# Scans of a recurrence placed behind biased scores, ACT's copies and tanh placed later, and more filler products ahead of an attention loop

## The chip, the cores and the metric

The kernel runs on the 8 cores of one Trainium2 chip, one batch item to a core. The metric is device time in microseconds (us) of the slowest core. Each core has a matrix engine (PE, with its weight loads shown apart as PEld), a vector engine (DVE), a scalar engine (ACT), GpSimd (POOL) and a queue engine (SP) that issues most transfers. Every engine works through its own list of instructions in the order in which they were written; what one engine needs of another it waits for by a semaphore.

## The reference

The model is a decoder of two layers with layer norms ahead of every block, on x and a context of shape 8 x 256 x 128. The part that the change touches is the first layer:

```python
x = x + _L0_attn_ref(_layernorm(x), W, b, Wd)         # minGRU: gates, a scan over 256 tokens, output product Wd
x = x + _L0_xattn_ref(_layernorm(x), ctx, ctx, dist, ...)  # 16 heads of 8; scores - log(dist) * |scale|; softmax
x = x + _L0_ffn_ref(_layernorm(x), router_w, w1, w2)  # 8 experts, top 2, places limited over the whole batch
x = x + _L1_attn_ref(_layernorm(x), ...)              # gated linear attention, 16 heads
x = x + _L1_xattn_ref(_layernorm(x), ctx, ctx, ...)   # mLSTM, 4 heads
x = x + _L1_ffn_ref(_layernorm(x), Wg, W1, b1, W2, b2)  # 8 experts, top 2
```

The minGRU's recurrence is h_t = f_t h_(t-1) + i_t g(h~_t) in log space. The experts of the first mixture keep only a limited number of tokens, counted over all eight items, so a core must know the routing of every item.

## The kernel before

Each core therefore computes the recurrence and the cross attention of all eight items, one item after the other, and only the rest for its own item. An item is a **slot** (k = 0 to 7). A slot has 16 **units**, a unit being a pair of heads for one tile of 128 queries; there are 128 units (`ALL_UNITS`). For each unit the engines do, in this order: PE makes the scores into bank 3 or 4 (L1057), DVE adds the distance bias and takes the minimum in one instruction per head, two per unit (L1598, `mix` and `mneg`), ACT takes exp of each head (L801, `prob`), PE turns the weights (L1076, four transposes into bank 5 or 6), ACT or, for units 0 and 1 of a slot, DVE copies them out (L788, L1581, `pT`), and PE weighs the values for four units at once (L1098, bank 7). The turn runs 2 units behind the scores, the copy 3, the weighing 4. The scores of unit u wait until the biased scores of unit u - 2 are done, as they use the same bank:

```python
if unit >= 2:
    pe.wait_ge(s_biased.sem, unit - 1)
```

Around the units of slot k lie the other **lanes**, written as Python generators: the recurrence of a later slot (`rnn(k)`: norm, turns, gate products L938, tanh L725, a candidate L1433, the gate product L1528, two scans L1533, the rnn output L947 into bank 0, and the add of it to the residual, `x_in`, L1536), the projections of a later slot (`proj(k)`), the outcome of a finished slot (`outcome(k)`: ACT copies the weighed values from bank 7, L817, and PE multiplies them with the head weights, L1131, for the routing), the opening, and the experts of the first mixture for the core's own item (`first_moe`: up product L1180, tanh L837, `hid` L1729 on DVE, down product L1161, copy L842).

The order on each engine is set by numbers. A lane yields the time at which its next step is due, in slots (a unit is 1/16), and `together` always takes the lane with the smallest due time next; nothing is timed when the kernel runs. `unit_at(unit)` is unit/16; `rnn_at(k, step)` is k - 2.25 + step for slots from 3 on, so that a step number 1/16 larger comes one unit later; `proj_at`, `out_at` and `moe_at` are alike. For slot 1 the numbers are microseconds of the opening (`SECOND_RNN`, `SECOND_PROJ`), turned into slots by `open_at`. Within a lane the steps keep their order, and a step whose number is below the one ahead of it simply follows it. The steps of the change are, in the rnn lane, 0.61 (gate product), 0.01 and 0.5 (the two scans), 0.8 (the rnn output on PE) and 0.89 (the add x_in).

`keep_clock(n)` puts n products on zeros (L925) into PE's list, so that PE has work while it would wait. `copied_by_act(unit)` says whether ACT or DVE copies the turned weights of a unit.

After the eight slots come the ranks of the routing, the sum over the experts, the linear attention and the mLSTM, and the second mixture; the change doesn't touch them.

Of the kernel before, what the change touches and what calls it, by code (L numbers as in the profile page):

```python
# [37 lines left out]
UNITS = NT * (H // 2)  # L38
ALL_UNITS = SLOTS * UNITS
# [10 lines left out]
RNN_AHEAD = (None, None, -0.12)  # L50
PROJ_AHEAD = (None, -0.18, -0.08)

# [6 lines left out]

SECOND_PROJ = {0.05: 20.7, 0.07: 20.75, 0.14: 20.8, 0.01: 26.5, 0.35: 35.2, 0.44: 35.6, 0.56: 38.6}  # L60

TURN_LAG, COPY_LAG, WEIGH_LAG = 2, 3, 4

ACT_COPIES = (2, 3, 4, 5, 6, 7, 8, 9, 10, 11, 12, 13, 14, 15)


# [22 lines left out]
def copied_by_act(unit):  # L89
    return unit % UNITS in ACT_COPIES  # L90

# [27 lines left out]
def decoder(nc, a, out):  # L119
    with ExitStack() as ctx:  # L120
# [281 lines left out]
        def open_at(us):  # L402
            return (us - OPENING_US) / SLOT_US

        def rnn_at(k, step):
            if k == 1:
                return open_at(SECOND_RNN[round(step, 3)])
            return k - 2.25 + step - (RNN_AHEAD[k] if k < len(RNN_AHEAD) else 0)

# [300 lines left out]
        def _(act):  # L710
# [101 lines left out]
            def outcome(k):  # L812
                yield out_at(k, 0.02)
                act.wait_ge(pv_done.sem, pv_done.at(k, OCTETS))
                if k >= 1:
                    act.wait_ge(heads_psum.sem, k)
                nc.scalar.copy(value[:], bank[VALUE][:].rearrange("p (r t) -> p r t", r=2)).then_inc(value_ready.sem, 1)  # L817
                if k == 0:
                    yield out_at(k, 0.29)
                    act.wait_ge(attnT_psum.sem, 1)  # L820
                    nc.scalar.copy(attnT[:], bank[ROUTE][:, 0:S]).then_inc(attnT_ready.sem, 1)
# [8 lines left out]
            def first_moe():  # L830
                for e in range(NE):
                    for c2 in range(2):
                        yield moe_at(e, c2, 0.07)
                        act.wait_ge(up_psum[0].sem, 2 * e + c2 + 1)
# [79 lines left out]
        def _(pe):  # L914
# [44 lines left out]
            def opening():  # L959
# [38 lines left out]
                yield open_at(27.5)  # L998
                keep_clock(3, VALUE)
                yield open_at(29.8)  # L1000
# [38 lines left out]
            def attention():  # L1039
# [21 lines left out]
                def wait_copied(unit):  # L1061

                    k, u = divmod(unit, UNITS)
                    by_act = sum(copied_by_act(n) for n in range(u + 1))
                    if copied_by_act(unit):
                        pe.wait_ge(pT_act.sem, pT_act.at(k, by_act))
                    else:
                        pe.wait_ge(pT_dve.sem, pT_dve.at(k, u + 1 - by_act))
# [915 lines left out]
```

## Time and profile before

| what | us |
|---|---|
| median of 3 runs (341.99 to 348.0) | 347.52 |
| the profiled execution | 340.43 |
| its span on the slowest core (core 7) | 338.7 |
| spans of cores 0 to 7 | 338.3, 338.6, 332.5, 336.4, 335.1, 337.0, 338.5, 338.7 |

| engine, core 7 | busy us | share of the span |
|---|---|---|
| PE | 303.1 | 90% |
| ACT | 243.6 | 72% |
| DVE | 232.6 | 69% |
| POOL | 69.5 | 21% |

The span runs from the first instruction of a core to its last. In the rows below a time at the start of a line is microseconds from the start of that core's span, L is a line of the kernel before, and brackets at the end tell how long an engine was idle ahead of the instruction and what released it. A busy PE is a modelled value: matmuls overlap, so the distance from the start of one group to the start of the next says more than a group's own length. PEclk, or the clock, is the granted clock of PE as a share of full speed.

### The profile page before, as it was taken

To read this page: it belongs to the slowest core of one execution; us is meant where nothing else is said; L and a number is where in the kernel's file an instruction comes from. 1 tells how busy PE (TensorE), PEld (TensorE's weight loads), DVE (VectorE), ACT (ScalarE), POOL (GpSimd) and SP (SyncE) were. 2 spreads that over 40 slices of the span, in tenths; PEclk is the share of its full clock that TensorE was granted. 3 is DMA by queue.
4 is the path that set the end of the run, shared out by engine and by line. 5 is a ranking of instruction groups with operands and counts; after the bars stand their busy time and mean duration, and the time that the engine had idled before them with its cause. 6 is when DMAs were issued, how large, how long until landed. Compare 5 with 4: busy or idle time off the path is not lost.

```text
span 338.7 us, 8409 instructions; the slowest of 8 cores (332.5 to 338.7 us)
## 1 busy us (share of the span) xinstructions
PE 303.1 (90%) x2821; PEld 251.2 (74%) x2821; DVE 232.6 (69%) x973; ACT 243.6 (72%) x560; POOL 69.5 (21%) x95
## 2 busy tenths in 40 slices
PE   1887778999899999999999989999978998979996
PEld 1676557777778887878888867789857785857995
DVE  3567767689979979989969968667528584542112
ACT  1784696999899999989989989888862321314541
POOL 4133232052241250250250140000000230220000
PEclk9999997999999999999999999999999999987999
DMA  7745159439248128416015115931120000000000
GB/s 188 242 136 138 32 137 276 134 105 198 60 120 208 33 66 184 114 56 149 3 46 135 26 38 140 273 95 37 63 63 2 0 0 2 0 0 2 2 2 15
DMA packets 27003, 29.83 MB, mean 88 GB/s; under 512 B 2984, under 2 KB 21808, under 8 KB 25968
## 3 DMA queue, kind: packets, MB, share of 16 engines
q1 hardware_dynamic: 26960, 29.29, 32.6%
q8 instruction: 23, 0.38, 0.5%
q14 instruction: 20, 0.16, 0.2%
HBM read 24.95 MB, written 4.33 MB: 86 GB/s over the span
## 4 chain that ended last, share of the span: by engine, by line
PE 65%; DVE 10%; ACT 7%; issue 7%; DMA 6%; SPq 2%; POOL 2%; DVEq 0%; POOLq 0%; ACTq 0%
PE bank L1076 12%; PE bank L1161 8%; PE bank L1098 8%; PE bank L1057 6%; PE bank L1347 5%; PE bank L938 4%; PE bank L1180 4%; DMA kr<-bounce_k 3%; ACT prob L801 2%; PE bank L947 2%; ACT pT L788 2%; PE bank L930 2%; PE bank L1131 2%; DMA rnn_pack<-in_rnn_pack 2%; PE bank L925 1%
## 5 line engine op out<-in xcount | busy, mean ns | idle before, releaser
L801 ACT ACTIVATE prob<-mix,mneg 128x256 f32<-128x256 f32 x256 | 120.3, 511 | 10.1 <-DVE mneg L1598 10.0
L1598 DVE CUSTOM_DVE_ANT_0 mix<-bank,nb 128x256 f32<-128x256 f32 x256 | 97.1, 418 | 20.6 <-PE bank L1057 19.0
L1076 PE MATMUL bank<-rnn_pack,prob 128*128 128x128 f32 x512 | 79.0, 277 | 3.9 <-ACT pT L788 3.7
L1076 PEld LDWEIGHTS bank<-rnn_pack,prob 128*128 128x128 f32 x512 | 58.4, 141 | 14.7 <-issue 6.4
L788 ACT COPY pT<-bank 128x512 f32<-128x512 f32 x112 | 64.9, 580 | 6.2 <-PE bank L1076 6.2
L1057 PE MATMUL bank<-kr,qr 72*128 72x256 bf16 x256 | 49.4, 274 | 6.2 <-DVE mneg L1598 3.5
L1098 PE MATMUL bank<-pT,v_pad 128*32 128x128 f32 x1024 | 35.2, 279 | 3.4 <-ACT pT L788 3.1
L1098 PEld LDWEIGHTS bank<-pT,v_pad 128*32 128x32 f32 x1024 | 26.9, 111 | 12.0 <-ACT pT L788 7.0
L1057 PEld LDWEIGHTS bank<-kr,qr 72*128 72x128 bf16 x256 | 23.4, 99 | 15.5 <-DVE mneg L1598 6.9
L1161 PE MATMUL bank<-w_down,hid 128*128 128x128 f32 x256 | 31.1, 275 | 0.0
L1161 PEld LDWEIGHTS bank<-w_down,hid 128*128 128x128 f32 x256 | 30.2, 192 | 0.4
L925 PE MATMUL bank<-idle_zeros 128*128 128x256 f32 x120 | 28.8, 385 | 1.0 <-ACT y_exp L848 1.0
L938 PE MATMUL bank<-n_rnn_xnT,rnn_pack 128*128 128x256 f32 x96 | 28.6, 411 | 1.1 <-ACT n_rnn_xnT L717 1.1
L925 PEld LDWEIGHTS bank<-idle_zeros 128*128 128x128 f32 x120 | 21.9, 190 | 4.2 <-ACT y_exp L848 1.1
L907 ACT ACTIVATE hid<-bank,later_pack 128x256 f32<-128x256 f32 x32 | 13.4, 471 | 14.5 <-PE bank L1347 14.3
L725 ACT ACTIVATE mix<-bank,b_rnn_half 128x256 f32<-128x256 f32 x48 | 20.8, 476 | 3.3 <-PE bank L938 3.3
L1598 DVE DVE_READ_ACCUMULATOR2_ANT mneg<- 128x1 f32 x256 | 21.2, 83 | 0.0
L938 PEld LDWEIGHTS bank<-n_rnn_xnT,rnn_pack 128*128 128x128 f32 x96 | 17.3, 206 | 3.8 <-ACT n_rnn_xnT L717 1.7
L1877 DVE SCALAR_TENSOR_TENSOR x_e<-bank,gate,x_e 128x128 f32<-128x128 f32 x16 | 4.9, 346 | 20.2 <-PE bank L1161 20.2
L1347 PE MATMUL bank<-n_moe_xnT,w_up 128*128 128x256 f32 x64 | 18.0, 435 | 0.0
L642 POOL TENSOR_TENSOR mix<-mix,qk_p 128x512 f32<-128x512 f32 x7 | 8.1, 1160 | 45.0 <-DVE qk_p L1571 45.0
L1180 PE MATMUL bank<-n_moe_xnT,w_up 128*128 128x256 f32 x64 | 16.6, 381 | 0.6 <-DVE hid L1729 0.6
(269 smaller groups left out, 433.4 us busy)
## 6 DMA issues: line engine op xcount, KB each, us to landing
w_up<-in_w_up SPq DMA_DIRECT2D x8, 512.0 KB, 7.3
w_down<-in_w_down SPq DMA_DIRECT2D x8, 512.0 KB, 8.5
qr<-bounce_q SPq DMA_DIRECT2D x18, 192.0 KB
kr<-bounce_k SPq DMA_DIRECT2D x18, 192.0 KB
nb<-in_dist SPq DMA_DIRECT2D x8, 256.0 KB, 5.0
bounce_k<-qk_p SPq DMA_DIRECT2D x8, 192.0 KB, 2.5
bounce_q<-qk_p SPq DMA_DIRECT2D x7, 192.0 KB, 2.2
kr<-bounce_k SPq DMA_DIRECT2D x12, 96.0 KB
```

The costliest lines, as they stand in the source:

```text
L725: ins = nc.scalar.activation(dst[:, e], gate_bank(k, g)[:, e * S:(e + 1) * S], ACT.Tanh, bias=b_rnn_half[:, g * EH + e:g * EH + e + 1], sc ...
L788: nc.scalar.copy(pT[:, unit % PT_RING], bank[TURN + unit % 2][:]).then_inc(pT_act.sem, 1)
L801: last = nc.scalar.activation(prob[:, unit % PROB_RING, j], sc[:, unit % SC_RING, j], ACT.Exp, scale=-1.0, bias=mneg[:, k % 2, col:col + 1])
L925: nc.tensor.matmul(bank[idle][:, 0:S], idle_zeros[:, 0:P], idle_zeros[:], start=True, stop=True)
L938: ins = nc.tensor.matmul(gate_bank(k, g)[:, half(e)], w_rnn[:, c * P:(c + 1) * P], n_rnn.xnT[:], start=True, stop=True)
L1057: last = nc.tensor.matmul(bank[SCORE + unit % 2][:, half(j)], qr[:, k % 2, h, tok(qt)], kr[:, k % 2, h, :], start=True, stop=True)
L1076: last = nc.tensor.transpose(bank[TURN + unit % 2][:, tok(NT * j + kt)], prob[:, unit % PROB_RING, j, tok(kt)], ident[:])
L1098: last = nc.tensor.matmul(bank[VALUE][g * GROUP:(g + 1) * GROUP, to:to + P], window, pT[:, unit % PT_RING, tok(NT * j + kt)], start=first, ...
L1161: last = nc.tensor.matmul(to[:, tok(n)], hid[:, e % HID_RING, c, tok(n)], w_down[:, e, c], start=(c == 0), stop=(c == FC - 1))
L1180: last = nc.tensor.matmul(moe_bank(e, bank[RNN])[:, half(c)], w_up[:, e, f:f + P], n_moe.xnT[:], start=True, stop=True)
L1347: last = nc.tensor.matmul(bank[2 * (e % 2) + c2][:, half(c)], w_up[:, e, f:f + P], n_moe.xnT[:], start=True, stop=True)
L1598: last = nc.vector.tensor_tensor_reduce(sc[:, unit % SC_RING, j], bank[SCORE + unit % 2][:, j * S:(j + 1) * S], nb[:, k, qt], 1.0, BIG, AL ...
```

## The change

It has six parts, all of them numbers that set an order or a count.

1. `LATER_STEPS`: in slots 2 to 7 the gate product of the recurrence moves from step 0.61 to 0.78, the two scans from 0.01 and 0.5 to 0.82 and 0.86, the rnn output from 0.8 to 0.88 and the add from 0.89 to 0.93.
2. `outcome`: ACT's copy of the weighed values moves from 0.02 to 0.07 of a slot behind the last weighing.
3. `first_moe`: ACT's tanh of experts 5, 6 and 7 moves from step 0.07 to 0.10.
4. `LAST_ACT_COPIES`: in the last slot units 13 and 15 are copied by DVE in place of ACT; the count that PE waits for follows.
5. `PROJ_AHEAD[2]` goes from -0.08 to -0.12, so slot 2's projections come 0.04 of a slot later; `SECOND_PROJ` places the first turn of slot 1's second norm at 32.2 us of the opening.
6. The opening has 6 filler products in place of 3 ahead of the first scores.

```diff
--- before.py
+++ after.py
@@ -48,7 +48,7 @@
 EARLY_EXPERTS = 5
 
 RNN_AHEAD = (None, None, -0.12)
-PROJ_AHEAD = (None, -0.18, -0.08)
+PROJ_AHEAD = (None, -0.18, -0.12)
 
 OPENING_US, SLOT_US = 30.5, 27.0
 
@@ -57,11 +57,14 @@
               0.6: 19.2, 0.615: 19.6, 0.75: 22.2, 0.76: 22.7, 0.61: 23.2, 0.01: 23.9, 0.5: 24.6, 0.8: 25.7, 0.89: 26.9,
               0.99: 17.95, 0.97: 18.9}
 
-SECOND_PROJ = {0.05: 20.7, 0.07: 20.75, 0.14: 20.8, 0.01: 26.5, 0.35: 35.2, 0.44: 35.6, 0.56: 38.6}
+SECOND_PROJ = {0.21: 32.2, 0.05: 20.7, 0.07: 20.75, 0.14: 20.8, 0.01: 26.5, 0.35: 35.2, 0.44: 35.6, 0.56: 38.6}
+
+LATER_STEPS = {0.61: 0.78, 0.01: 0.82, 0.5: 0.86, 0.8: 0.88, 0.89: 0.93}
 
 TURN_LAG, COPY_LAG, WEIGH_LAG = 2, 3, 4
 
 ACT_COPIES = (2, 3, 4, 5, 6, 7, 8, 9, 10, 11, 12, 13, 14, 15)
+LAST_ACT_COPIES = (2, 3, 4, 5, 6, 7, 8, 9, 10, 11, 12, 14)
 
 
 HV = HD + 1
@@ -87,7 +90,7 @@
 
 
 def copied_by_act(unit):
-    return unit % UNITS in ACT_COPIES
+    return unit % UNITS in (LAST_ACT_COPIES if unit >= ALL_UNITS - UNITS else ACT_COPIES)
 
 
 def together(*lanes):
@@ -405,6 +408,7 @@
         def rnn_at(k, step):
             if k == 1:
                 return open_at(SECOND_RNN[round(step, 3)])
+            step = LATER_STEPS.get(round(step, 3), step)
             return k - 2.25 + step - (RNN_AHEAD[k] if k < len(RNN_AHEAD) else 0)
 
         def proj_at(k, step):
@@ -810,7 +814,7 @@
                         turned_copy(unit - COPY_LAG)
 
             def outcome(k):
-                yield out_at(k, 0.02)
+                yield out_at(k, 0.07)
                 act.wait_ge(pv_done.sem, pv_done.at(k, OCTETS))
                 if k >= 1:
                     act.wait_ge(heads_psum.sem, k)
@@ -830,7 +834,7 @@
             def first_moe():
                 for e in range(NE):
                     for c2 in range(2):
-                        yield moe_at(e, c2, 0.07)
+                        yield moe_at(e, c2, 0.07 if e < EARLY_EXPERTS else 0.10)
                         act.wait_ge(up_psum[0].sem, 2 * e + c2 + 1)
                         if e >= HID_RING:
                             act.wait_ge(down_psum[0].sem, e - HID_RING + 1)
@@ -996,7 +1000,7 @@
                     last = nc.tensor.matmul(bank[ROUTE][:, r * NE:(r + 1) * NE], to_spot[:, r], wowr[:], start=True, stop=True)
                 last.then_inc(fold_psum, 1)
                 yield open_at(27.5)
-                keep_clock(3, VALUE)
+                keep_clock(6, VALUE)
                 yield open_at(29.8)
                 keep_clock(2, VALUE)
 
@@ -1061,7 +1065,7 @@
                 def wait_copied(unit):
 
                     k, u = divmod(unit, UNITS)
-                    by_act = sum(copied_by_act(n) for n in range(u + 1))
+                    by_act = sum(copied_by_act(unit - n) for n in range(u + 1))
                     if copied_by_act(unit):
                         pe.wait_ge(pT_act.sem, pT_act.at(k, by_act))
                     else:
```


The instructions of POOL and SP keep their order. On the other three it changes at these places, among others.

PE, around the rnn output of slot 6 (slots 3, 4, 5 and 7 look the same). The scores are `bank<-kr,qr` into banks 3 and 4, the transposes `bank<-rnn_pack,prob`, the rnn output `bank0<-wd_rnn,mix`, an expert's up product `bank2<-n_moe_xnT,w_up`. Before:

```order
L1057 MATMUL bank3<-kr,qr 128x256 x2
L1076 MATMUL bank5<-rnn_pack,prob 128x128 x4
L947 MATMUL bank0<-wd_rnn,mix 128x128 x4
L1057 MATMUL bank4<-kr,qr 128x256 x2
L1076 MATMUL bank6<-rnn_pack,prob 128x128 x4
L1180 MATMUL bank2<-n_moe_xnT,w_up 128x256 x2
L1057 MATMUL bank3<-kr,qr 128x256 x2
L1076 MATMUL bank5<-rnn_pack,prob 128x128 x4
L1057 MATMUL bank4<-kr,qr 128x256 x2
```

After:

```order
L1061 MATMUL bank3<-kr,qr 128x256 x2
L1080 MATMUL bank5<-rnn_pack,prob 128x128 x4
L1061 MATMUL bank4<-kr,qr 128x256 x2
L1080 MATMUL bank6<-rnn_pack,prob 128x128 x4
L1184 MATMUL bank2<-n_moe_xnT,w_up 128x256 x2
L1061 MATMUL bank3<-kr,qr 128x256 x2
L951 MATMUL bank0<-wd_rnn,mix 128x128 x4
L1080 MATMUL bank5<-rnn_pack,prob 128x128 x4
L1061 MATMUL bank4<-kr,qr 128x256 x2
```

The rnn output has moved past the scores and the transposes of one unit, the up product of the expert and the scores of one more unit.

DVE, around the two scans of the same slot. The biased scores are `mix,mneg<-bank,nb`, with the read of their minimum in the row behind; the gate product is `mix<-mix 128x512`, the scans `mix<-mix 128x256 x2` (the same operation's name in this listing), the add `x_in<-bank0,x_in`, and `hid` belongs to an expert. Before:

```order
L1528 SCALAR_TENSOR_TENSOR mix<-mix 128x512
L1533 SCALAR_TENSOR_TENSOR mix<-mix 128x256 x2
L1598 ISA mix,mneg<-bank4,nb 128x256
L1598 ISA mneg 128x1
L1598 ISA mix,mneg<-bank4,nb 128x256
L1598 ISA mneg 128x1
L1729 SCALAR_TENSOR_TENSOR hid<-hid,bank2 128x512
L1598 ISA mix,mneg<-bank3,nb 128x256
L1598 ISA mneg 128x1
L1598 ISA mix,mneg<-bank3,nb 128x256
L1598 ISA mneg 128x1
L1536 TENSOR_TENSOR x_in<-bank0,x_in 128x256
```

After:

```order
L1532 SCALAR_TENSOR_TENSOR mix<-mix 128x512
L1602 ISA mix,mneg<-bank4,nb 128x256
L1602 ISA mneg 128x1
L1602 ISA mix,mneg<-bank4,nb 128x256
L1602 ISA mneg 128x1
L1537 SCALAR_TENSOR_TENSOR mix<-mix 128x256 x2
L1733 SCALAR_TENSOR_TENSOR hid<-hid,bank2 128x512
L1602 ISA mix,mneg<-bank3,nb 128x256
L1602 ISA mneg 128x1
L1602 ISA mix,mneg<-bank3,nb 128x256
L1602 ISA mneg 128x1
L1540 TENSOR_TENSOR x_in<-bank0,x_in 128x256
```

The two scans have moved past the two biased scores of one unit; the add keeps its place between the biased scores of two units. In slot 2 the two scans and the gate product stand apart, each with one or two biased scores between, and the rnn output comes straight ahead of the scores that were behind it before.

ACT, around the copy of the weighed values in slot 4 (`value<-bank`; tanh of the gates is `mix<-bank,b_rnn_half`). Before:

```order
L801 ACTIVATE prob<-mix,mneg 128x256
L725 ACTIVATE mix<-bank,b_rnn_half 128x256
L817 COPY value<-bank 128x512
L725 ACTIVATE mix<-bank,b_rnn_half 128x256
L801 ACTIVATE prob<-mix,mneg 128x256 x5
L788 COPY pT<-bank 128x512
L725 ACTIVATE mix<-bank,b_rnn_half 128x256 x2
```

After:

```order
L805 ACTIVATE prob<-mix,mneg 128x256
L729 ACTIVATE mix<-bank,b_rnn_half 128x256 x2
L805 ACTIVATE prob<-mix,mneg 128x256 x2
L821 COPY value<-bank 128x512
L805 ACTIVATE prob<-mix,mneg 128x256 x3
L792 COPY pT<-bank 128x512
```

The copy has moved past one tanh of the gates and two exps.

## Rows read from the trace of the kernel before

**Rows 1.** Spans and mean granted clock by core.
```profile
core 2: 332.5 us, clock 0.994
```

**Rows 2.** Busy time by stretch, core 7: us, PE, PEld, DVE, ACT, POOL, clock, DMA.
```profile
150.00:180.00 30.00, 29.82 (x320) 25.01 (x319) 26.29 (x116) 28.75 (x69) 10.09 (x13) 1.00 0.29 76
sum 150.00, PE 144.05 PEld 118.85 DVE 130.41 ACT 140.66 POOL 40.37; mean PE 28.81 PEld 23.77 DVE 26.08 ACT 28.13 POOL 8.07
```

**Rows 3.** Timeline of PE, core 7, 157 to 163 us: start, length, instruction.
```profile
157.75 1.13 PE L947 MATMUL bank<-wd_rnn,mix 128*128 128x128 f32 x8
...
158.94 0.60 PE L1076 MATMUL bank<-rnn_pack,prob 128*128 128x128 f32 x4
159.37 1.03 PE L1180 MATMUL bank<-n_moe_xnT,w_up 128*128 128x256 f32 x4
160.24 0.39 PE L1057 MATMUL bank<-kr,qr 72*128 72x256 bf16 x2
...
161.02 0.39 PE L1057 MATMUL bank<-kr,qr 72*128 72x256 bf16 x2
```

**Rows 4.** Timeline of DVE, core 7, 154 to 162 us.
```profile
156.33 1.27 DVE L1533 TENSOR_TENSOR_SCAN mix<-mix 128x256 f32<-128x256 f32 x2
...
158.19 0.68 DVE L1729 SCALAR_TENSOR_TENSOR hid<-hid,bank 128x512 f32<-128x512 f32 x1
...
159.47 0.42 DVE L1536 TENSOR_TENSOR x_in<-bank,x_in 128x256 f32<-128x256 f32 x1
```

**Rows 5.** Timeline of ACT, core 7, 157 to 162 us.
```profile
157.68 0.61 ACT L788 COPY pT<-bank 128x512 f32<-128x512 f32 x1
```

**Rows 6.** Timeline of all engines, core 7, 122.8 to 126.2 us.
```profile
122.83 0.59 ACT L817 COPY value<-bank 128x512 f32<-128x512 f32 x1 [0.51 <-PE bank L1098]
...
123.31 0.48 ACT L725 ACTIVATE mix<-bank,b_rnn_half 128x256 f32<-128x256 f32 x1
...
123.47 1.08 PE L1131 MATMUL bank<-spot_wowr,value 128*128 128x108 f32 x8
...
123.68 2.10 ACT L801 ACTIVATE prob<-mix,mneg 128x256 f32<-128x256 f32 x5
...
125.51 0.59 PE L938 MATMUL bank<-n_rnn_xnT,rnn_pack 128*128 128x256 f32 x2
...
126.15 0.48 ACT L725 ACTIVATE mix<-bank,b_rnn_half 128x256 f32<-128x256 f32 x1
```

**Rows 7.** Busy time by stretch, core 7, around the hole at 50 us.
```profile
50.00:52.00 2.00, 0.30 (x4) 0.07 (x3) 1.97 (x6) 0.83 (x3) 0.00 (x0) 1.00 0.70 168
52.00:54.00 2.00, 2.00 (x13) 1.99 (x14) 1.34 (x8) 2.00 (x5) 0.00 (x0) 0.68 0.89 193
54.00:56.00 2.00, 2.00 (x29) 1.45 (x31) 1.48 (x6) 1.40 (x4) 0.00 (x0) 0.50 1.00 311
```

**Rows 8.** Timeline of PE: fillers, first scores, first head product; core 0, then core 2.
```profile
28.55 1.46 PE L925 MATMUL bank<-idle_zeros 128*128 128x256 f32 x6
33.36 0.61 PE L1057 MATMUL bank<-kr,qr 72*128 72x256 bf16 x4 [3.35 <-DMA qr<-bounce_q]
...
72.64 1.08 PE L1131 MATMUL bank<-att_pack,value 128*128 128x108 f32 x8
...
31.08 0.61 PE L1057 MATMUL bank<-kr,qr 72*128 72x256 bf16 x4 [1.29 <-DMA qr<-bounce_q]
...
66.76 0.92 PE L1131 MATMUL bank<-att_pack,value 128*128 128x108 f32 x6
```

**Rows 9.** Groups of DVE by line, core 7: busy us, mean ns, idle before by releaser.
```profile
L1581 DVE COPY pT<-bank 128x512 f32<-128x512 f32 x16 | 11.0, 688 | 7.5 <-PE bank L1076 7.5
...
L1536 DVE TENSOR_TENSOR x_in<-bank,x_in 128x256 f32<-128x256 f32 x7 | 2.9, 420 | 1.1 <-PE bank L947 1.1
```

**Rows 10.** Waits of ACT, core 7, 60 to 210 us: us in total, times, longest.
```profile
ACT value L817 <- PE bank L1098: 3.6, 6, 0.9
...
ACT prob L801 <- DVE mneg L1598: 1.9, 6, 0.6
```

## The prediction

> **What bounds the kernel now.** I first read the spans by core [rows 1]. The page's core, core 7, needs 338.7 us, core 2 only 332.5, with the same program and a clock that stayed nearly full: so some 6 us of the slowest core's time are spells of half clock, and the program itself is worth about 332.5. The profiled execution took 340.43 us, 1.7 more than its span. My sum is made against that execution; it lies 2.0% below the median of the three runs shown (347.52) and 0.5% below the lowest of them (341.99). A measurement of this kernel can tell about 2% from no change, and I compare with executions that are as little disturbed as the profiled one.
>
> Then I read the busy time in the five stretches that hold the steady slots. Over 150 us PE was busy for 144.05, ACT for 140.66, DVE for 130.41 [rows 2]. PE has 5.95 us without work, 1.2 per slot; ACT has 1.9. A slot is thus a ring of three engines in which PE leads and ACT follows by 2%. Work that is moved within DVE costs nothing while PE's queue stays full; a wait that stops PE is paid nearly in full. So the question about each edit is whether PE's queue, in its new order, stands still anywhere.
>
> **The rnn step of a later slot (slots 3 to 7, five times).** Take the site at 155 to 161 us; the PE and DVE orders in the section on the change belong to it. Call the units by their score products: S(n), S(n+1), S(n+2), S(n+3), and B(u) the two biased scores of unit u on DVE. S(u+2) overwrites what B(u) reads, so it waits for B(u). Before, PE put the eight rnn output products between S(n) and S(n+1), at 157.75 [rows 3]; they ended near 158.88 and the residual add x_in on DVE, issued at 159.47 behind B(n), never waited [rows 4]. The change sends the two scans behind B(n-1), and the rnn output behind S(n+2). The add keeps its place: after B(n), before B(n+1).
>
> Now lay out the new order with the old durations.
> - DVE: from 156.33 it did the scans and then B(n-1), and came to hid at 158.19 [rows 4]. The new order does the same work with the two exchanged, so hid still starts near 158.19 and B(n) is still done by 159.5, as the start of x_in behind it shows. B(n-1) itself is ready 1.2 earlier. The scans end near 158.2, far ahead of the place where PE now wants them. So DVE loses nothing up to here.
> - PE: S(n+1) no longer has the rnn output ahead of it and can start where that stood, at 157.75 or before. The transposes of weights behind it wait for a copy on ACT that runs from 157.68 to 158.29 [rows 5], so they start at 158.33 in place of 158.94; 0.43 later the up product of an expert starts, and 0.87 later, at 159.63, S(n+2) (the pitches from 158.94 to 159.37 to 160.24) [rows 3]. It needs B(n), which is done by then. S(n+2) holds PE for at most the 0.39 of its row; the rnn output (1.13) begins between 159.85 and 160.0 and ends near 161.0.
> - DVE again: x_in waits for it, and starts at 161.05 in place of 159.47. DVE stands still for about 1.55 us between B(n) and x_in. B(n+1), behind it in DVE's order, is late by as much.
> - PE again: S(n+3), which started at 161.02 right after B(n+1), waits for B(n+1) and starts near 162.6. Behind it in PE's queue stand 32 products with the value columns and the next transposes, and ACT's exp of unit n+1 waits for the same B(n+1). All three engines are late by about 1.55.
>
> What is late next: everything in the slot, because PE has 1.2 us of idle per slot to take it up in, and part of that idle belongs to other waits. Bounds for one slot: 0.35 (all of PE's idle absorbs it) to 1.6 (none). I take 1.55, as the rows around the site show PE without a hole and the later waits of a slot shift with the ring. Five slots: **+7.75** (1.75 to 8.0).
>
> **ACT's value copy, 0.05 of a slot later.** Before, ACT stood for 0.51 us until the copy could start at 122.83, and the head products of PE began at 123.47, right behind it [rows 6]. Now a tanh (pitch 0.37, from 123.31 to 123.68) and two exps (five in a row took 2.10, a pitch of 0.40) are taken ahead of the copy. ACT is free for them from 122.32, so the copy starts near 123.4 and the head products near 124.0. ACT's wait of 0.5 is filled. On PE the head products stand ahead of the next transposes and of two gate products, whose end releases ACT's tanh; before, that tanh started at 126.15, 0.05 after the last gate product (125.51 and 0.60) [rows 6]. So the 0.5 is passed on to tanh wherever gates follow. Bounds: -0.5 (ACT's filled wait shortens the ring) to +0.5 per slot; I take +0.45, since PE leads. Five slots: **+2.25** (-2.5 to +2.5).
>
> **Slot 2 and the opening.** In slot 2 the scans come between single units in the new order too, but the rnn output comes directly before the first unit that waits for the add, so no new stall arises. Before, PE was busy for 0.30 of the 2 us from 50 to 52, at a clock of 1.00; then the granted clock went to 0.68 and 0.50, its lower level of 1.2 GHz, over the next 4 us [rows 7]; PE's next scores waited for biased scores that stood behind the scans (1.27 for the two, as in [rows 4]). With them ahead of the scans this hole should shrink. That clock spell cost core 7 0.32 x 2 + 0.50 x 2 = 1.6 us of full-speed work, the hole itself 1.7. The later norm turn and the projection's new place move work off this hole or into it; I bound slot 2 by -3.3 and 0.
>
> Six fillers take 1.46 us, so three more cost about 0.7 us of PE, where it stood idle until the query tile landed: 3.35 us on core 0 [rows 8]. Their cover is that wait; without it they would cost 0.7. What they could buy is the clock: from the first score to the first head product core 0 took 72.64 - 33.36 = 39.28 us, core 2 only 66.76 - 31.08 = 35.68 [rows 8]. So up to 3.6 on a core with an early spell of half clock. A hole of 2.65 remains of the 3.35, so I give this half its price at most. For the slowest core I put slot 2 and the opening together at **-1.9** (-6 to +0.7).
>
> **The end of attention.** Two copies of the last slot go from ACT (0.61 each [rows 5]) to DVE (0.69) [rows 9]: at most +0.2 in a chain of transposes, copies and weighing, at best -0.6, if ACT is late; I take +0.1. The later tanh of experts 5 to 7 lets an exp (0.40) or a copy go ahead, six times. Where ACT stood idle ahead of the tanh that is won, at most 0.4 x 6 = 2.4; where hid on DVE and the down product are waited for it is lost, as much at most. PE has other units queued there, so both lie beside its work, and I take 0. Together **+0.1** (-3.0 to +2.6).
>
> **Sum.** 340.4 + 7.75 + 2.25 - 1.9 + 0.1 = **348.6 us**, 2.4% slower than the profiled execution.
>
> **The rivals.**
> - *The ring absorbs it, or the clock pays for it.* The stall exists, but PE's own 1.2 us per slot takes up most of it, or the opening gives back its full 3.6 and slot 2 its 3.3. For it: the spread of 6 us between cores with one program. Against it: the late spells at 300 us and the holes that are left. 340.4 + 10.0 - 6 = 344.4, or 340.4 + 1.75 + 2.25 - 1.9 = 342.5: within 2%.
> - *Faster.* Biased scores go ahead of the scans, so that ACT's waits vanish: over the five steady slots it waited 3.6 us for the value copy and 1.9 for biased scores [rows 10]. With the clock's 1.9 and no new stall: 340.4 - 3.6 - 1.9 - 1.9 = 333. It decides if the rnn output ends before B(n) does, at 159.5: PE would have to reach it 1.5 us sooner than my layout says. Against it: the copy on ACT that ends at 158.29 comes before it, and 0.43 + 0.87 + 0.2 + 1.1 of PE's work stand between.
> - *The new stall costs clock as well.* Five holes of 1.3 us on PE per core; if each brings a spell like that from 52 on (1.6 us of work) [rows 7], 340.4 + 8.2 + 8 = 356.6. For it: the hole of 1.7 at 50 us did so. Against it: the steady slots around are far denser, and the granted clock was 1.00 in each of the five stretches [rows 2]. The Trainium skill, "TensorE: Matmul & The Clock Gate", section "HAM oscillation — how this bites in real kernels", says that pauses of PE between groups of matmuls let the clock fall and that the matmuls after a pause then run slow. By that rule alone the sum would be 356.6; by the rows of the steady slots it stays at 348.6. The trace agrees with the rule after the hole at 50 us.
> - *It does nothing.* The order differs in every slot, so this holds only if all of them hide in PE's idle time: 340 to 341; it goes with the first.
>
> **How the numbers follow.** The forecast (the stall at x_in, 345 to 352): 0.43. Absorbed, paid by the clock, or nothing: 0.29. Faster: 0.18. Stall with clock spells: 0.10. Slower by over 2% begins at 347.2, which the forecast's own range passes at a third, so slower is 0.29 + 0.10 = 0.39. Faster by over 2% begins at 333.6; the fast case lies about it, with 0.15 below and 0.03 above. Within 2% are 0.14 + 0.29 + 0.03 = 0.46. The range 336 to 355.5 leaves out the fast case below and the top of the last one.
>
> **What would show it.** Right: in slots 3 to 7 DVE idle before the x_in add, released by the rnn output, about 1.5 us each, 7 to 8 in all (before: 1.1 in the whole kernel, once [rows 9]), PE waiting for biased scores ahead of S(n+3), and slots of 28 to 29 us between head products. The value copy: ACT's wait for the weighed values gone and the head products 0.5 later against the scores around them. The clock: no or shorter half-clock spells before 60 us. Wrong: x_in without idle time before it, or slots no longer than before; then the stall was sized from a PE that is freer than its rows look.

## The result and the profile after

| what | before | after |
|---|---|---|
| median, us | 346.52 (341.99 to 348.0, 5 runs) | 353.71 (352.36 to 376.07, 5 runs) |
| ratio to before | | 1.031, 95% interval 1.026 to 1.036 |
| span of the slowest core, profiled | 338.7 | 351.6 |
| the same, by PE, ACT, DVE busy | 303.1, 243.6, 232.6 | 307.8, 243.2, 233.7 |

The changed kernel is 3.1% slower; with a span of 338.7 us that is 10.5 us. The ratio leaves out executions in which a die ran at a lower clock (such as 370.52 and 376.07 after), while the medians hold them, so it is not their quotient of 1.021. The forecast was 348.6 us, with a range up to 355.5 that holds 353.7. The sum pointed the right way and its main mechanism was right. It was 5 us short, and the largest single chance (0.46) had been given to "within 2%", which did not come.

PE's busy time hardly rose, so its waits did. Over the same 150 us as in [rows 2], the sums of the changed kernel (page's core, core 6; columns as there) are these:

```profile
sum 150.00, PE 135.31 PEld 111.44 DVE 124.74 ACT 131.59 POOL 38.51; mean PE 27.06 PEld 22.29 DVE 24.95 ACT 26.32 POOL 7.70
```

PE lost 8.7 us of work in 150, ACT 9.1 and DVE 5.7: all three stand, as a ring with one late member does. The waits of that stretch, by engine (us in total, times, longest), name it:

```profile
DVE x_in L1540 <- PE bank L951: 8.0, 5, 1.6
...
ACT prob L805 <- DVE mneg L1602: 14.1, 14, 2.5
ACT mix L729 <- PE bank L942: 2.5, 5, 0.5
...
PE bank L1061 <- DVE mneg L1602: 8.5, 9, 1.3
PE bank L1135 <- ACT value L821: 2.1, 5, 0.4
```

Line numbers are higher by 4. DVE's add x_in waits for PE's rnn output five times, 1.38 us in slot 3 and 1.65 in each of the other four; before, no such wait stood in these slots (the 1.1 us of [rows 9] belong to slot 2). ACT's wait for biased scores went from 1.9 to 14.1 us, and its 3.6 us of waiting for the value copy [rows 10] are gone. In their place PE waits for that copy (2.1 us), and ACT's tanh for the gate products (2.5 us).

The site that the prediction laid out lies at 165 to 173 us on core 6. First PE, then DVE, then ACT, with the waits in brackets:

```profile
167.15 0.38 PE L1061 MATMUL bank<-kr,qr 72*128 72x256 bf16 x2
168.03 0.63 PE L1080 MATMUL bank<-rnn_pack,prob 128*128 128x128 f32 x4 [0.50 <-ACT pT L792]
168.50 1.04 PE L1184 MATMUL bank<-n_moe_xnT,w_up 128*128 128x256 f32 x4
169.37 0.38 PE L1061 MATMUL bank<-kr,qr 72*128 72x256 bf16 x2
169.59 1.05 PE L951 MATMUL bank<-wd_rnn,mix 128*128 128x128 f32 x8
...
172.24 0.39 PE L1061 MATMUL bank<-kr,qr 72*128 72x256 bf16 x2 [1.15 <-DVE mneg L1602]
```

```profile
166.51 1.26 DVE L1537 TENSOR_TENSOR_SCAN mix<-mix 128x256 f32<-128x256 f32 x2
...
170.69 0.42 DVE L1540 TENSOR_TENSOR x_in<-bank,x_in 128x256 f32<-128x256 f32 x1 [1.65 <-PE bank L951]
```

```profile
172.22 0.51 ACT L805 ACTIVATE prob<-mix,mneg 128x256 f32<-128x256 f32 x1 [1.77 <-DVE mneg L1602]
```

The weighing ahead of the site started at 164.99 here and at 155.38 before, so 9.61 us are to be taken off. S(n+2) then stands at 159.76 (layout: 159.63), the rnn output at 159.98 (159.85 to 160.0), x_in at 161.08 (161.05) and S(n+3) at 162.63 (162.6).

**A measure that the clock doesn't disturb.** Spells of half clock fall on different cores in each execution, so a span mixes them with the program. The distance from a slot's first head product to the next slot's (the interval) does not have them, except where a spell falls into it. The starts are read from PE's timeline; the table gives the smallest distance over the eight cores of the profiled execution. On core 7 the first of these products started at 69.6 and the last group's last at 254.1 before; after, at 69.7 and 265.0. These are the rows (first and last start):

```profile
L1135 PE MATMUL bank<-spot_wowr,value x56: 215/277/360, 98.4 to 265.0; 128*128 128x108 f32 x28, 128*128 128x36 f32 x28
L1135 PE MATMUL bank<-att_pack,value x8: 215/277/360, 69.7 to 70.5; 128*128 128x108 f32 x4, 128*128 128x36 f32 x4
```

| kernel | slot 1 | 2 | 3 | 4 | 5 | 6 | 7 | sum | to before |
|---|---|---|---|---|---|---|---|---|---|
| before | 26.72 | 27.11 | 26.96 | 26.53 | 25.80 | 27.39 | 23.13 | 183.64 | |
| after | 28.66 | 28.72 | 29.09 | 28.67 | 27.45 | 27.72 | 24.09 | 194.40 | +10.76 |
| x1, output earlier | 27.92 | 27.33 | 27.69 | 27.26 | 26.05 | 27.74 | 24.10 | 188.09 | +4.45 |
| x2, no moved rnn steps | 27.31 | 27.12 | 27.48 | 27.06 | 25.84 | 27.72 | 24.09 | 186.62 | +2.98 |
| x3, scans only | 28.00 | 27.55 | 27.91 | 27.49 | 26.28 | 27.73 | 24.09 | 189.05 | +5.41 |
| x4, before with rnn steps | 28.67 | 28.73 | 28.57 | 28.14 | 27.41 | 27.39 | 23.13 | 192.04 | +8.40 |
| y1, before with value copy | 27.26 | 27.11 | 27.48 | 27.05 | 25.84 | 27.33 | 23.13 | 185.20 | +1.56 |
| y2, before with last copies | 26.72 | 27.12 | 26.95 | 26.52 | 25.79 | 27.38 | 23.35 | 183.83 | +0.19 |
| y3, before with later tanh | 26.72 | 27.11 | 26.96 | 26.53 | 25.79 | 26.99 | 24.66 | 184.76 | +1.12 |
| y4, before with the opening | 27.30 | 27.11 | 26.96 | 26.53 | 25.80 | 27.38 | 23.13 | 184.21 | +0.57 |
| z2, output later | 29.11 | 29.17 | 29.53 | 29.10 | 27.89 | 27.72 | 24.09 | 196.61 | +12.97 |
| z3, tanh of 5 and 6 | 26.73 | 27.11 | 26.96 | 26.52 | 25.79 | 27.00 | 24.15 | 184.26 | +0.62 |

The rnn step done in interval 1 belongs to slot 3, and so on to slot 7 in interval 5. The 10.76 us are about the whole of the slowdown. The first slot, from its first scores to its first head product, lies ahead of these intervals; without a spell of half clock it took 35.67 us before and 36.63 after.

### The profile page after: what moved, and what is told of

Same layout as the page of the kernel before. It is cut to its first block, busy times and chain, and to the rows that moved or that the text cites. A ratio compares the mean times of both kernels' runs of the same rounds, so it can differ in the third digit from the quotient of the medians.

```text
span 351.6 us, 8421 instructions; the slowest of 8 cores (347.2 to 351.6 us)
## 1 busy us (share of the span) xinstructions
PE 307.8 (88%) x2827; PEld 254.3 (72%) x2827; DVE 233.7 (66%) x975; ACT 243.2 (69%) x558; POOL 69.8 (20%) x95
## 4 chain that ended last, share of the span: by engine, by line
PE 52%; ACT 18%; DVE 13%; issue 12%; DMA 2%; POOL 1%; SPq 1%; DVEq 0%; POOLq 0%; ACTq 0%
PE bank L1080 9%; PE bank L1165 8%; ACT prob L805 7%; PE bank L1102 5%; PE bank L1351 4%; ACT pT L792 4%; PE bank L1061 4%; PE bank L942 3%; PE bank L1135 2%; PE bank L1184 2%; ACT mix L729 2%; DVE mix L1602 2%; PE bank L951 2%; PE bank L934 2%; DMA qr<-bounce_q 1%
## 5 line engine op out<-in xcount | busy, mean ns | idle before, releaser
L805 ACT ACTIVATE prob<-mix,mneg 128x256 f32<-128x256 f32 x256 | 122.0, 513 | 25.7 <-DVE mneg L1602 25.4
L1080 PE MATMUL bank<-rnn_pack,prob 128*128 128x128 f32 x512 | 80.9, 282 | 5.9 <-ACT pT L792 5.3
L1080 PEld LDWEIGHTS bank<-rnn_pack,prob 128*128 128x128 f32 x512 | 59.7, 144 | 18.3 <-ACT prob L805 8.8
L792 ACT COPY pT<-bank 128x512 f32<-128x512 f32 x110 | 63.8, 580 | 7.0 <-PE bank L1080 7.0
L1061 PE MATMUL bank<-kr,qr 72*128 72x256 bf16 x256 | 50.1, 278 | 10.5 <-DVE mneg L1602 8.8
L929 PE MATMUL bank<-idle_zeros 128*128 128x256 f32 x126 | 30.1, 385 | 1.0 <-ACT y_exp L852 1.0
L929 PEld LDWEIGHTS bank<-idle_zeros 128*128 128x128 f32 x126 | 23.1, 190 | 4.3 <-ACT y_exp L852 1.1
L1585 DVE COPY pT<-bank 128x512 f32<-128x512 f32 x18 | 12.4, 689 | 9.8 <-PE bank L1080 9.8
L600 POOL TENSOR_TENSOR n_att_rstd<-n_att_ve,mhalf 128x2 f32<-128x2 f32 x8 | 5.9, 732 | 61.6 <-DVE n_att_ve L1430 55.4
```

Source lines behind the costliest of these rows:

```text
L792: nc.scalar.copy(pT[:, unit % PT_RING], bank[TURN + unit % 2][:]).then_inc(pT_act.sem, 1)
L805: last = nc.scalar.activation(prob[:, unit % PROB_RING, j], sc[:, unit % SC_RING, j], ACT.Exp, scale=-1.0, bias=mneg[:, k % 2, col:col + 1])
L929: nc.tensor.matmul(bank[idle][:, 0:S], idle_zeros[:, 0:P], idle_zeros[:], start=True, stop=True)
L1061: last = nc.tensor.matmul(bank[SCORE + unit % 2][:, half(j)], qr[:, k % 2, h, tok(qt)], kr[:, k % 2, h, :], start=True, stop=True)
L1080: last = nc.tensor.transpose(bank[TURN + unit % 2][:, tok(NT * j + kt)], prob[:, unit % PROB_RING, j, tok(kt)], ident[:])
```

## The experiments

**x1: the rnn output earlier.** One number of the changed kernel:

```diff
-LATER_STEPS = {0.61: 0.78, 0.01: 0.82, 0.5: 0.86, 0.8: 0.88, 0.89: 0.93}
+LATER_STEPS = {0.61: 0.78, 0.01: 0.82, 0.5: 0.86, 0.8: 0.83, 0.89: 0.93}
```

> The changed kernel with one number put back: the rnn output of slots 2 to 7 at step 0.83 in place of 0.88, so that PE does it right behind S(n+1), ahead of the transposes, the up product and S(n+2). DVE keeps the changed order. Theory (the add x_in waits for an rnn output that stands behind S(n+2)): DVE's idle time before x_in falls from 11.3 us to under 2, slots 3 to 7 become 1.0 to 1.5 us shorter each, the whole 5 to 8 us shorter than the changed kernel, that is 1.0 to 2.0% slower than before. Rival (the scans behind the biased scores are the loss, wherever the output stands): no change against the changed kernel, 3% slower than before.

The ratio to before is 1.017 (1.009 to 1.025), and the intervals of slots 2 to 5 are 1.4 us shorter than after, slot 1's 0.74. The add's idle time in the whole kernel went from 11.3 to 1.5 us (row of DVE's groups); in 60 to 220 us PE waits for the scans instead (core 7):

```profile
L1540 DVE TENSOR_TENSOR x_in<-bank,x_in 128x256 f32<-128x256 f32 x7 | 3.0, 424 | 1.5 <-PE bank L951 1.3
```

```profile
PE bank L951 <- DVE mix L1537: 1.9, 5, 0.4
```

DVE's order is that of the changed kernel, with the scans behind the biased scores. So the place of the rnn output makes most of the loss; the place of the scans makes only what is left against x2, 0.2 per slot, and 0.6 in slot 1, in which the add still waits 0.65 us.

**x2: without the moved rnn steps.** In the changed kernel:

```diff
-LATER_STEPS = {0.61: 0.78, 0.01: 0.82, 0.5: 0.86, 0.8: 0.88, 0.89: 0.93}
+LATER_STEPS = {}
```

> The changed kernel without the moved rnn steps (scans, rnn output and add where they were); value copy, tanh, last copies, projections and fillers stay changed. Theory: what is left is the value copy (0.45 in each of five slots), about 1 us of the last slot and nothing in the opening: 1.0% slower than before (0.5 to 1.8%), head products 27.0 to 27.6 us apart in slots 1 to 5. Rival (the rnn steps cost nothing, the value copy and the last slot are the loss): still 3% slower than before.

The intervals are 7.78 us shorter than after (1.35, 1.60, 1.61, 1.61, 1.61): the rnn steps carry that much, and the other five edits the +2.98 that stays. The time does not follow: the ratio is 1.025 (1.017 to 1.033), about 8.6 us. See v1 to v3.

**x3: scans late, output and add as before.** In the changed kernel:

```diff
-LATER_STEPS = {0.61: 0.78, 0.01: 0.82, 0.5: 0.86, 0.8: 0.88, 0.89: 0.93}
+LATER_STEPS = {0.61: 0.78, 0.01: 0.82, 0.5: 0.86}
```

> The changed kernel with the rnn output and the add at their old steps 0.8 and 0.89 and only the gate product and the scans late. PE now reaches the rnn output ahead of S(n+1), at about 157.6 us of the site that was laid out, and waits there for scans that end near 158.2. Theory: no idle time before x_in; PE waits 0.4 to 0.7 us per slot for the scans instead; 2 to 4 us slower than without the moved steps, 3 to 6 us faster than the changed kernel, 1.3 to 2.2% slower than before. Rival (x_in's wait is not what costs): as slow as the changed kernel.

Ratio 1.022 (1.016 to 1.028); the intervals are 5.35 us shorter than after and 2.43 longer than in x2. PE waits for the scans as expected, 0.66 us each time on core 7:

```profile
PE bank L951 <- DVE mix L1537: 3.3, 5, 0.8
```

**x4: the kernel before with the moved rnn steps alone.**

```diff
-PROJ_AHEAD = (None, -0.18, -0.08)
+PROJ_AHEAD = (None, -0.18, -0.12)
+LATER_STEPS = {0.61: 0.78, 0.01: 0.82, 0.5: 0.86, 0.8: 0.88, 0.89: 0.93}
...
+            step = LATER_STEPS.get(round(step, 3), step)
```

> The kernel before with the moved rnn steps alone (and slot 2's projections 0.04 later, which these steps need). Theory: x_in waits about 1.6 us in five slots and 1.8 in slot 2, 8 to 10 us in all; 2.2 to 2.9% slower than before. Rival (value copy and last slot carry the loss): less than 1% slower.

Ratio 1.025 (1.018 to 1.032), intervals +8.40, each of slots 2 to 5 longer by 1.61. The wait is there again at its full size; slot 2, in which the prediction foresaw no stall, shows one too (second row, 28 to 60 us):

```profile
DVE x_in L1539 <- PE bank L950: 8.0, 5, 1.6
...
DVE x_in L1539 <- PE bank L950: 1.8, 1, 1.8
```

**z2: the output one group later still.** In the changed kernel:

```diff
-LATER_STEPS = {0.61: 0.78, 0.01: 0.82, 0.5: 0.86, 0.8: 0.88, 0.89: 0.93}
+LATER_STEPS = {0.61: 0.78, 0.01: 0.82, 0.5: 0.86, 0.8: 0.91, 0.89: 0.93}
```

> The changed kernel with the rnn output of slots 2 to 7 later by one more group, behind the transposes that follow S(n+2) (step 0.91 in place of 0.88). Theory (DVE stands before x_in until PE comes to the output, and the ring is late by the wait): x_in waits 0.4 to 0.5 us more in each of slots 3 to 7, 10 to 10.5 us in all in place of 8.0, and each interval between head products of slots 1 to 5 grows by 0.4 to 0.5, from 28.7 to 29.1. Rival (the wait is taken up by idle time of the ring): intervals as in the changed kernel within 0.1.

A single time, 361.07 us. The five intervals grew by 0.45, 0.45, 0.44, 0.43 and 0.44, as if the ring had no slack at all. The wait in 60 to 220 us on core 7, in which slot 2's wait of 2.4 us now falls too, then three stretches of core 5:

```profile
DVE x_in L1540 <- PE bank L951: 12.6, 6, 2.4
```

```profile
145.00:147.00 2.00, 0.41 (x4) 0.11 (x2) 1.78 (x8) 0.25 (x1) 0.00 (x0) 1.00 0.96 299
147.00:149.00 2.00, 2.00 (x39) 1.71 (x38) 2.00 (x11) 2.00 (x6) 0.79 (x2) 0.87 0.21 53
149.00:151.00 2.00, 2.00 (x9) 1.70 (x9) 1.12 (x8) 1.22 (x4) 1.31 (x2) 0.50 0.00 0
```

Each wait of slots 3 to 7 grew by 0.44, to 1.82 and 2.09. Here the hole on PE was also followed by half clock on four of the eight cores near 146 us, which made that interval 1.65 us longer on them, and near 60 to 64 us, behind slot 2's wait, on six. The equal holes of the other slots brought it on one core (at 204 us) or on none.

**y1: the value copy alone.** In the kernel before:

```diff
-                yield out_at(k, 0.02)
+                yield out_at(k, 0.07)
```

> The kernel before with the value copy alone moved by 0.05 of a slot. The prediction's term is 0.45 us in each of five slots, 2.25 in all. The interval between head products without the moved rnn steps was longer than before by 0.59, 0, 0.52, 0.53, 0.04 in slots 1 to 5. Theory (the copy alone makes these): the same five numbers, 1.7 us, plus up to 0.6 once, since the first head products come later too; span 1.5 to 2.5 us longer on a core with the same clock. Rival (the projections and fillers make part of them): 0 to 0.2 in slots 1, 3 and 4.

The intervals grew by 0.54, 0, 0.52, 0.52 and 0.04, and the sixth shrank by 0.06, 1.56 in all; the ratio is 1.004 (0.999 to 1.009). The waits in 60 to 220 us show who pays: PE waits for the copy, and the tanh of ACT for the gate products behind the head products.

```profile
PE bank L1131 <- ACT value L817: 2.1, 5, 0.4
...
ACT mix L725 <- PE bank L938: 2.4, 5, 0.5
```

**y2 and y3: the end of attention in two halves.** In the kernel before, first the last slot's copies alone (with the count that PE waits for), then the later tanh alone:

```diff
+LAST_ACT_COPIES = (2, 3, 4, 5, 6, 7, 8, 9, 10, 11, 12, 14)
...
-    return unit % UNITS in ACT_COPIES
+    return unit % UNITS in (LAST_ACT_COPIES if unit >= ALL_UNITS - UNITS else ACT_COPIES)
```

```diff
-                        yield moe_at(e, c2, 0.07)
+                        yield moe_at(e, c2, 0.07 if e < EARLY_EXPERTS else 0.10)
```

> The kernel before with the copies of units 13 and 15 of the last slot put from ACT to DVE alone. The prediction's term is 0.1 us. The last interval between head products was 23.13 us before and 24.10 in each kernel with the change's last slot. Theory (the copies make all of it, since a copy takes 0.69 on DVE and stands in a chain of transposes, copy and weighing): 24.1 us, the intervals before it as in the kernel before. Rival (the later tanh of the experts makes it): 23.1 to 23.3.

> The kernel before with the tanh of experts 5 to 7 alone later. The prediction's term is 0. The next to last interval between head products was 27.39 before and 27.73 in each kernel with the change's experts. Theory: the tanh makes 0.3 in that interval and 0 to 0.4 in the last one. Rival (the copies make the last one alone): the last interval stays at 23.13.

The copies make 0.22 in the last interval (ratio 0.996, 0.990 to 1.002), so the theory put on record for y2 fell. The tanh makes it: 0.40 is won in the sixth interval and 1.53 lost in the last (times 344.62 and 368.80, no ratio). Two rows of PE in y3, core 6, 232 to 258 us, show how: the down product of an expert now waits for `hid`, which waits for the tanh, and the scores and transposes of whole units stand behind it.

```profile
233.13 2.02 PE L1161 MATMUL bank<-w_down,hid 128*128 128x128 f32 x16 [0.79 <-DVE hid L1729]
242.13 2.02 PE L1161 MATMUL bank<-w_down,hid 128*128 128x128 f32 x16 [0.59 <-DVE hid L1729]
```

**z3: the later tanh for experts 5 and 6 only.** In the kernel before:

```diff
-                        yield moe_at(e, c2, 0.07)
+                        yield moe_at(e, c2, 0.10 if e in (5, 6) else 0.07)
```

> The kernel before with the later tanh for experts 5 and 6 only, not for 7. With all three the next to last interval was 27.00 (before 27.39) and the last one 24.66 (before 23.13). Theory (experts 5 and 6 lie beside full units and win where ACT waited, expert 7 lies on the path at the end of attention and loses): 27.0 and 23.1 to 23.4, 0.2 to 0.4 us won. Rival (expert 6's later hid and down product push into the last interval): 27.0 and over 24.

27.00 and 24.15 (one time, 342.77): the rival held. Experts 5 and 6 lose 1.0 us of the 1.5 already, so nothing is to be won with them.

**y4, z1, w1: the opening.** The opening's three edits alone, as in the change, then the kernel before with 14 and with 9 filler products:

```diff
-                keep_clock(3, VALUE)
+                keep_clock(14, VALUE)
```

> The kernel before with the opening's edits alone: 6 fillers in place of 3, slot 2's projections 0.04 of a slot later, the first turn of slot 1's second norm at 32.2 us. The prediction's term for opening and slot 2 is -1.9 us. Theory A (fillers hold the clock): early spells of half clock gone or halved on most cores, first slot 35.7 to 37 us on all, 0.5 to 1.5% faster. Theory B, which the changed kernel speaks for (five of its eight cores still had a spell near 35 us): spells come as before, first slot 35.7 to 41 us by the core, time within 0.7% of before.

> The kernel before with 14 filler products in place of 3 ahead of the first scores (3.0 us of PE in place of 0.65), enough to cover the stretch from 29.7 to 32.5 us. It asks whether the fillers can do what the prediction let them do at half. Theory A (the hole ahead of the first scores makes the early half-clock spells): no spell before 45 us on six or more of the cores, first slot 35.7 to 36.5 us there, 0.5 to 1.5% faster. Theory B (the sparse stretch from 32 to 38 us, behind the first scores, makes them): spells as often as before, first scores up to 1 us later, time within 0.7% of before.

> The kernel before with 9 filler products in place of 3 ahead of the first scores. A product of keep_clock runs as two instructions of 0.216 us, so 6 more products are 2.6 us of PE; the wait for the query tile that they stand in was 1.0 to 4.2 us long on the cores of these runs. Theory: with 14 products (4.8 us more) the spells at 33 to 39 us were gone but the fillers outlasted the wait by about 1.4 us; with 9 most cores still wait a little, first scores start as before, spells before 45 us come on four cores or fewer, and the time is 0 to 1.0% shorter than before. Rival: the spells only move (to 40 or 55 us), first slots are 37 us or more on most cores, and the time is within 0.4% of before.

The ratios are 1.004 (0.999 to 1.009), 1.007 (1.002 to 1.013) and 1.007 (1.002 to 1.012). With the change's 6 products a spell of half clock still began between 35 and 39 us on six of eight cores, and slot 1 became 0.58 longer. With 14 no spell began before 39 us, but the first scores came when the fillers ended, at 34.7 to 36.1 us, with no wait left; with 9 none began before 37 us. Spells then came between 37 and 41 or near 55 us, on four cores with 14 products and six with 9. So some moved, but others went away: half clock that began before 60 us adds up, over the eight cores, to 20 us with 14 products and 34 with 9, against 51 to 92 in the eight traces with 3 and 38 to 72 in the seven with 6. The time did not fall with it. PE's rows of core 4 (14 products) and core 0 (9 products):

```profile
29.28 6.21 PE L925 MATMUL bank<-idle_zeros 128*128 128x256 f32 x28
35.33 0.60 PE L1057 MATMUL bank<-kr,qr 72*128 72x256 bf16 x4
```

```profile
29.53 4.05 PE L925 MATMUL bank<-idle_zeros 128*128 128x256 f32 x18
33.78 0.61 PE L1057 MATMUL bank<-kr,qr 72*128 72x256 bf16 x4 [0.20 <-DMA qr<-bounce_q]
```

A filler product is two instructions (28 for 14), so 14 take 6.2 us and not the 3.0 put on record. No kernel with more fillers was faster than before; the theories that expected that fell.

**v1, v2, v3: why x2 is slower than its intervals.** x2 once more, x2 without any of the opening's edits (the fillers, `PROJ_AHEAD` and `SECOND_PROJ` as in the kernel before), and x2 with only the fillers taken back:

```diff
-                keep_clock(6, VALUE)
+                keep_clock(3, VALUE)
```

> The changed kernel without the moved rnn steps once more, beside two forms of it on one chip. Its intervals between head products were 3.0 us longer than before in all, but its time 8.6 us longer. Theory: PE's own instructions came late at two places (waits of 1.5 and 3.9 us that are put down to the issue, near 66 and 114 us, on two of eight cores), and the half-clock spells behind them make the rest; these come again on one to three cores, 1.5 to 2.7% slower than before. Rival: the first measurement was a chance of that chip; 0.7 to 1.2% slower.

> The same without the opening's edits too (3 fillers, slot 2's projections and slot 1's second norm as before), so that the value copy, the last copies and the tanh are left. Theory (the opening's edits shift PE's list and slot 1's work so that instructions come late): no wait on the issue of 1 us or more near 66 us, 0.5 to 1.2% slower than before. Rival (late instructions belong to any kernel of this speed, or to the chip): such waits as with the opening's edits, the time equal within 0.5%.

> The same with only the three extra fillers taken back, slot 2's projections and slot 1's second norm staying changed. Theory: if the fillers shift PE's list, the waits on the issue vanish as in the form without the opening's edits (0.5 to 1.2% slower than before); if the projections do it, they stay (1.5 to 2.7% slower).

v1 repeats x2: ratio 1.016 (1.007 to 1.024). The intervals of the three are equal within 0.1 us in sum. v2 is at 1.010 (1.005 to 1.016), about 3.6 us, near the +2.93 of its intervals; v3 gave 347.8 us without a ratio. The ranges of v1 and v2 overlap, so their times alone do not tell them apart. In v1, on cores 0, 2 and 5, PE stands for over 4 us with nothing that the profile shows to wait for. The row of core 5:

```profile
67.47 1.01 PE L1080 MATMUL bank<-rnn_pack,prob 128*128 128x128 f32 x4 [5.02 <-issue]
```

Such waits of 2.9 to 5.0 us near 66 us stand in x1, x2, x3 and v1, on one to three cores. These are the kernels with 6 fillers whose ring is not, or less, slowed by the stall at x_in. In v2 and v3, which have 3, none of that size stands; smaller ones of 1.0 to 1.6 us, near 66 or 112 us, are in x2, x3, y4, v2 and z3. The fillers alone do not make them: z1 and w1, with 14 and 9, have none above 0.6 us, and z3 and v2 have theirs with 3.

The traces show more of it. All 18 waits of this kind above 0.6 us, in any kernel and on any core, lie at the same two places of PE's list, behind its 699th or its 1723rd record (1024 apart, with weight loads and waits on semaphores counted). In each, a transfer of 16 KB that the profile marks as "instruction" had begun 2.3 to 3.1 us before PE went on. In v1 it began at 65.0 us on core 5, with PE already idle, and at 56.6 on core 3, which shows no wait. So it was most likely its own next instructions that PE waited for; why they came late on some cores, and whether the fillers have a part in it, stays open.

## Why the prediction was right or wrong

**Right: the stall at x_in.** The term was +7.75 us for five slots. Taking the steps out shortens the intervals by 7.78 (x2), putting them alone into the kernel before lengthens them by 8.40 with slot 2's projections (x4), and the instant of each step agrees within 0.15 us. That 7.78 lies so near 7.75 is in part luck: slot 3's wait is 1.38 and the other four are 1.65, where 1.55 was taken for all. Putting only the rnn output back takes the stall away, but for 0.65 us in slot 3 (x1), and moving it on adds its whole delay (z2). The bound that let PE's idle time absorb most of it (0.35 per slot) was far off.

**Right in mechanism, too large: the value copy.** The term was +2.25; the copy alone makes 1.56 in the intervals (y1). It is passed on to tanh as laid out, 0.5 at a time, but in three of five intervals. The one of slot 2 shows none and the one of slot 5 only 0.04; why was not tried.

**Wrong: "no new stall arises" in slot 2.** The rnn output stands ahead of the scores that need the add, but DVE comes to the add 1.8 us before it. The prediction asked which scores on PE need the add, and not what DVE holds behind it. The hole at 50 us did shrink as said: PE was busy for 1.29 of the 2 us there on core 1, where [rows 7] have 0.30 on core 7, and only core 6 had a spell near 55 us:

```profile
50.00:52.00 2.00, 1.29 (x11) 0.80 (x9) 2.00 (x9) 2.00 (x6) 0.00 (x0) 1.00 0.72 182
52.00:54.00 2.00, 2.00 (x40) 1.56 (x41) 1.21 (x5) 2.00 (x6) 0.00 (x0) 1.00 0.79 201
```

A new hole of 1.31 us came behind x_in, which waited 1.76 us there (before, on core 2 at full clock: 0.37); on core 7:

```profile
57.46 0.39 PE L1061 MATMUL bank<-kr,qr 72*128 72x256 bf16 x2 [1.31 <-DVE mneg L1602]
```

**Wrong: "slot 2 and the opening together at -1.9".** This is the first step that failed: the clock that six fillers were to buy. Nothing was won: the first slot is 0.96 us longer without a spell, and five of eight cores still had a spell before 38 us. The price was misread as well. The row of six fillers that was costed shows three products, two instructions each, so three more cost 1.3 us, not 0.7 (0.216 from one instruction to the next). And the edits of slot 1's and slot 2's norms and projections, bounded but not laid out, cost 0.58 in slot 1 (y4; fillers alone left that interval at 26.73 in z1 and w1). Beside the value copy only 0.05 of it is left in the intervals (x2 against v2).

**Wrong: the end of attention at +0.1.** Copies +0.2 as bounded, but the tanh +1.12 (y3); in the changed kernel the last two intervals are 1.29 longer. The second step that failed is "PE has other units queued there, so both lie beside its work": PE takes its list in order, and the down product that waits for `hid` stands ahead of them.

**Wrong: where the forecast was put against the 2%.** The measured parts are 7.8 for the rnn steps and 3.0 for the rest, against 7.75 and 0.45 in the sum: 2.5 us, or 0.7%, were missing, and with them the sum would have stood at 3.2%, clear of the 2% bound. The rest is about 1.6 for the value copy (2.25 in the sum), 1.3 for the end of attention (0.1) and 0.05 for the opening (-1.9, with slot 2): the opening's credit, which did not come, and the tanh put at 0 made the shortfall, and the oversized value copy hid a part of it. The other half of the 5 us is the base: 353.7 less the 10.5 us of the change is 343.2, where the sum began at 340.4, a single execution. Nor were the 6 us between cores 7 and 2 all half clock: 1.3 of them are first scores that came at 32.35 us on core 7 and at 31.08 on core 2.

**The rivals.** "Faster" fell at the point that had been named: the rnn output did not end before B(n) did. Where it was put earlier (x1), the intervals were still longer than without the moved steps. "The ring absorbs it" fell by z2, where the ring took up nothing. "The stall costs clock as well" did not come in the changed kernel, whose granted clock was 1.00 in all five steady stretches, but half clock did follow in z2, whose waits are 0.4 us longer, on some cores. That is what the Trainium skill, "TensorE: Matmul & The Clock Gate", section "HAM oscillation — how this bites in real kernels", says of pauses between groups of matmuls. The trace agrees with it in z2, where a stretch with PE busy for 0.41 of 2 us came ahead of the fall; the changed kernel has pauses of 1.2 us without one. Nor does such a hole always bring a fall: the one near 50 us, 1.70 us long, was there on all eight cores before, and the clock fell within 1 us behind it on five.

No version here beats the kernel before beyond its interval; y2, the last copies alone, is nearest (0.996, 0.990 to 1.002).

## What to carry to other kernels

When a producer moves back in one engine's list, look at what stands behind its consumer on the other engine, and lay out the new order with the old durations: each start came out within 0.15 us here. If the consumer stays in place, the whole in-order ring stops there, and where, as here, three engines are over 80% busy, nothing of it comes back. Fill an idle engine's list only after counting what an instruction costs as the trace prints it, and lay out each of the small edits too: five of them made 3 us, over a quarter of the loss.

## What the hardware showed that was not expected

- Distances between the same points of the program agree within 0.03 us over eight cores in slots 3, 4 and 7 of every trace (but for spells of half clock in z2), while the spans of one execution differ by 6 us; most of that difference is half-clock spells and late first scores.
- PE stood for 0.65 to 5.0 us without a wait for another engine, 18 times in eight kernels, always behind the 699th or 1723rd record of its list and until 2.3 to 3.1 us after a 16 KB transfer marked "instruction" had begun.
- Filling the hole ahead of the first scores with 14 products cut the half clock that began before 60 us to 20 us in sum over the cores, from 51 to 92 with 3, and saved no time (ratio 1.007).
